# Local attention with scores and values in 64-row tiles, without zero padding, on eight Trainium2 cores

## The chip, the cores and the metric

The program runs on all 8 cores of one Trainium2 chip. Each core takes one row of the batch and computes it alone; nothing passes between cores. The time of a run is that of the slowest core, in device microseconds. Three timed runs of the kernel before gave 464.16, 465.19 and 465.91 us; their median, 465.19 us, is what a forecast is compared with. The trace comes from one profiled execution.

## The reference

The input x is 8 x 512 tokens x 128 features. It is normalised to xn, and two branches start from xn:

```python
xn = _layernorm(x)
s = _L0_attn_ref(xn, ...)          # chunks of 12 tokens, 24 keys, tanh soft cap
g = silu(_L0_ffn_ref(xn, ...))     # six layers
x = x + s * g

# one of the six layers of _L0_ffn_ref:
x = attn_layer(shift_tokens(x), Wqkv[i], ...) + x
x = ffn_layer(shift_tokens(x), ...) + x
# attn_layer: 16 heads of 64, l2-normalised and rotated q and k,
# windows of 32 queries that see 64 keys (own window and the one before):
sim  = einsum('bhwie,bhwje->bhwij', bq, bk2) * 8
attn = softmax(where(mask, -max, sim))
out  = einsum('bhwij,bhwje->bhwie', attn, bv2)
# then out @ Wo; ffn_layer: layernorm, W1 (128 to 682), gelu gate, W2
```

The change is in the two products of local attention, sim and out, and in the copies around them.

## The kernel before

A unit is one layer, one block of 128 tokens and one half (8) of the heads: 6 x 4 x 2 = 48 units. The program goes through slots, one for each unit, and in slot u it projects queries, keys and values of unit u (L302 to L304, three matmuls of split precision for each), normalises unit u-1, takes the scores of unit u-2 and the values of unit u-3, and copies the result of unit u-4 out. An even slot also runs the first part of a block's feed-forward network (variance, gates, up projection), an odd slot the rest (out projection L598, down projection L497, centring L626). The order on each engine is written by hand, one list for even and one for odd slots, and a list of single steps for the tail after slot 47; engines wait for one another by semaphores that count units. The chunk branch is spread over the slots: bias steps in slots 4 to 15, and three groups from slots 17, 27 and 37 on, each with scores (L374), a tanh and an exponential two slots on, values in two halves (L385, added by VectorE at L1228) and a projection (L558).

The eight PSUM banks are fixed: A, BB, VB for the projections, T0 and T1 for transposes, SC for scores, O for the values of local attention, C for the feed-forward part.

**Scores (L327).** A unit has 4 pairs of heads and 4 windows. The transposed queries qT hold each window block-diagonally: 128 rows (two heads of 64), 64 columns (32 queries of the first head, 32 of the second), with zeros elsewhere. One matmul for a pair and a window takes these as weights and moves 64 keys of both heads; windows go to the upper or lower 64 partitions of bank SC in turn. A mask matmul (L517, score_masks) opens the bank with the mask and the scores are added to it. VectorE takes maxima (L1080) and differences (L1089) from the bank, ScalarE the exponential (L753), and the weights are transposed (L314) into T0.

**Values (L341).** The transposed weights pt hold two windows in 128 rows, likewise with zeros beside each block: ScalarE copies 64 partitions (L703), VectorE the other 64 (L1071). One matmul takes 128 x 64 values as weights and moves 64 columns into bank O, and ScalarE copies the bank to oT (L692, attention_out), which feeds the out projection.

ScalarE also copies transposed queries (L771, two copies of 64 partitions) and keys (L780) out of T1 and T0. In its hand-written order attention_out is the first work of an even slot, and in an odd slot it stands behind the square of the keys (L843). In the tail a table load (L937, L942) and the last copies stand in a fixed order with it.

## Time and profile before

| what | us |
|---|---|
| median of 3 runs (464.16 to 465.91) | 465.19 |
| the profiled execution | 463.92 |
| its span on the slowest core | 462.1 |
| busy: TensorE (PE) | 432.3, 94% |
| busy: VectorE (DVE) | 415.0, 90% |
| busy: ScalarE (ACT) | 392.2, 85% |
| busy: GpSimd (POOL) | 330.0, 71% |

The span runs from the first to the last instruction on a core; the rest of the execution's time lies around it. PE is a stream of matmuls, PEld its weight loads, which run beside it. The trace keeps two records for each fp32 matmul, so 16 matmuls stand as x32 in a timeline. In a row of a timeline the duration runs to the end of the last instruction of a group, and the next row may start a little before that, since instructions overlap. What stands in brackets at a row's end is the idle time before it and whom the engine waited for. The granted clock (PEclk) is given as a share of full speed; over the whole span it is 0.99 on this core.

### The profile page before, as it was taken

To read this page: it belongs to the slowest core of one execution; us is meant where nothing else is said; L and a number is where in the kernel's file an instruction comes from. 1 tells how busy PE (TensorE), PEld (TensorE's weight loads), DVE (VectorE), ACT (ScalarE), POOL (GpSimd) and SP (SyncE) were. 2 spreads that over 40 slices of the span, in tenths; PEclk is the share of its full clock that TensorE was granted. 3 is DMA by queue.
4 is the path that set the end of the run, shared out by engine and by line. 5 is a ranking of instruction groups with operands and counts; after the bars stand their busy time and mean duration, and the time that the engine had idled before them with its cause. 6 is when DMAs were issued, how large, how long until landed. Compare 5 with 4: busy or idle time off the path is not lost.

```text
span 462.1 us, 15177 instructions; the slowest of 8 cores (458.1 to 462.1 us)
## 1 busy us (share of the span) xinstructions
PE 432.3 (94%) x5826; PEld 363.8 (79%) x5826; DVE 415.0 (90%) x744; ACT 392.2 (85%) x834; POOL 330.0 (71%) x312
## 2 busy tenths in 40 slices
PE   2787999999999999999999999899999999999984
PEld 1466788888888888888888888788888878888873
DVE  4877999999999998999999999999999999999873
ACT  3468899889999989988988998879989978888864
POOL 4866988858877956977876888768788867467210
PEclk9998999999999999999999999999999999999997
DMA  6862100512120512220322120231311001310000
GB/s 164 264 200 77 42 24 20 162 48 70 56 60 21 160 49 69 56 58 18 113 96 70 56 58 19 62 126 40 107 43 34 26 25 30 117 44 22 17 7 18
DMA packets 15295, 31.73 MB, mean 69 GB/s; under 512 B 2220, under 2 KB 6264, under 8 KB 14584
## 3 DMA queue, kind: packets, MB, share of 16 engines
q1 hardware_dynamic: 15224, 30.76, 22.4%
q8 instruction: 48, 0.79, 0.7%
q14 instruction: 23, 0.19, 0.1%
HBM read 18.39 MB, written 0.56 MB: 41 GB/s over the span
## 4 chain that ended last, share of the span: by engine, by line
PE 56%; ACT 19%; DVE 15%; issue 7%; DMA 2%; SPq 0%; ACTq 0%; DVEq 0%
PE ps L314 9%; PE ps L327 7%; PE ps L341 6%; PE ps L302 6%; PE ps L598 6%; PE ps L304 5%; PE ps L303 5%; PE ps L351 4%; ACT qT L771 3%; DVE rprod L1165 3%; DVE ssq L1108 2%; PE ps L497 2%; ACT L878 2%; ACT sq L843 2%; ACT kT L780 2%
## 5 line engine op out<-in xcount | busy, mean ns | idle before, releaser
L1165 DVE TENSOR_TENSOR rprod<-ps,tab 128x1024 f32<-128x1024 f32 x96 | 117.0, 1220 | 11.9 <-PE ps L304 7.9
L1299 POOL TENSOR_TENSOR qs<-rprod 128x512 f32<-128x512 f32 x96 | 122.4, 1290 | 0.1
L1335 POOL TENSOR_TENSOR pr<-pr,rinv 128x512 f32<-128x512 f32 x48 | 50.1, 1043 | 99.8 <-DVE rinv L1103 99.8
L1315 POOL TENSOR_TENSOR qs<-qs,rr 128x512 f32<-128x512 f32 x96 | 98.1, 1043 | 5.5 <-ACT rr L761 5.0
L302 PE MATMUL ps<-wh,xl 128*128 128x512 f32 x144 | 66.8, 464 | 8.1 <-DVE cob L1228 3.6
L327 PEld LDWEIGHTS ps<-kT,qT 128*64 128x64 f32 x1536 | 49.5, 139 | 17.7 <-issue 14.2
L327 PE MATMUL ps<-kT,qT 128*64 128x64 f32 x1536 | 56.1, 227 | 3.5 <-ACT kT L780 3.4
L314 PE MATMUL ps<-con,qs 128*128 128x128 f32 x384 | 58.6, 276 | 0.4 <-DVE pt L1071 0.4
L1108 DVE TENSOR_REDUCE ssq<-sq 128x16 f32<-128x1024 f32 x48 | 58.3, 1214 | 0.7
L304 PE MATMUL ps<-wh,xh 128*128 128x512 f32 x144 | 58.2, 404 | 0.0
L303 PE MATMUL ps<-wl,xh 128*128 128x512 f32 x144 | 58.0, 403 | 0.0
L771 ACT COPY qT<-ps 64x512 f32<-64x512 f32 x96 | 55.5, 578 | 0.6
L341 PE MATMUL ps<-pt,vsh 128*64 128x64 f32 x768 | 49.8, 228 | 1.0 <-issue 0.9
L341 PE MATMUL ps<-pt,vnat 128*64 128x64 f32 x768 | 47.6, 222 | 0.0
L314 PEld LDWEIGHTS ps<-con,qs 128*128 128x128 f32 x384 | 45.3, 143 | 2.5 <-issue 0.7
L598 PE MATMUL ps<-oT,wo 128*128 128x128 f32 x384 | 47.0, 276 | 0.3 <-ACT oT L692 0.2
L341 PEld LDWEIGHTS ps<-pt,vsh 128*64 128x64 f32 x768 | 39.3, 137 | 9.3 <-issue 6.9
L598 PEld LDWEIGHTS ps<-oT,wo 128*128 128x128 f32 x384 | 44.8, 192 | 0.6 <-ACT oT L692 0.6
L351 PE MATMUL ps<-fn,w 128*128 128x128 f32 (+1 forms) x288 | 40.9, 281 | 1.6 <-DVE fn L1038 1.6
L302 PEld LDWEIGHTS ps<-wh,xl 128*128 128x128 f32 x144 | 27.8, 193 | 16.2 <-issue 8.4
L341 PEld LDWEIGHTS ps<-pt,vnat 128*64 128x64 f32 x768 | 39.4, 138 | 0.0
L703 ACT COPY pt<-ps 64x512 f32<-64x512 f32 x48 | 27.8, 580 | 12.3 <-PE ps L314 12.1
(134 smaller groups left out, 965.4 us busy)
## 6 DMA issues: line engine op xcount, KB each, us to landing
vsh<-vnat SPq DMA_DIRECT2D x48, 192.0 KB, 2.4
raw<-in_Wqkv SPq DMA_DIRECT2D x5, 1536.0 KB, 9.4
wo<-in_Wo SPq DMA_DIRECT2D x6, 512.0 KB, 3.6
vsh<-vnat SPq DMA_DIRECT2D x36, 64.0 KB, 2.2
w<-in_W SPq DMA_DIRECT2D x6, 341.0 KB, 3.3
raw<-in_Wqkv SPq DMA_DIRECT2D x6, 256.0 KB, 7.6
w<-in_W SPq DMA_DIRECT2D x6, 192.0 KB, 2.6
rot<-in_rotary SPq DMA_DIRECT2D x1, 704.0 KB, 8.6
```

The costliest lines, as they stand in the source:

```text
L302: nc.tensor.matmul(dst, al, bh, start=True, stop=False)
L303: nc.tensor.matmul(dst, ah, bl, start=False, stop=False)
L304: return nc.tensor.matmul(dst, ah, bh, start=False, stop=True)
L314: last = nc.tensor.transpose(ps[:, dst, m * P:(m + 1) * P], src[:, m * P:(m + 1) * P], ident)
L327: last = nc.tensor.matmul(ps[strip:strip + DH, SC, col:col + DH], qT[:, u % 2, hp, w], kT[:, hf, hp, tb * P + w * WIN:tb * P + w * WIN + D ...
L341: last = nc.tensor.matmul(ps[e * DH:(e + 1) * DH, O, hp * P:(hp + 1) * P] .rearrange("p (a w i) -> p a w i", a=2, w=2)[:, :, wlo, :], v[:, ...
L598: last = nc.tensor.matmul(ps[:, ff_bank(first), 0:P], wo[:, p, :], oT[:, p, :], start=(p == 0), stop=(p == HP - 1))
L771: last = nc.scalar.copy(heads_apart(u, e), ps[e * DH:(e + 1) * DH, T1, :] .rearrange("p (g i) -> p g i", i=WIN))
L1108: nc.vector.tensor_reduce(ssq[:], sq[:].rearrange("p a (h d) -> p (a h) d", d=DH), AX_X, ALU.add).then_inc(ts["squares_summed"], 1)
L1165: return nc.vector.tensor_tensor(prod[:, :, j, :].rearrange("p c (h d) -> p c h d", d=DH), ps[:, bank, :].rearrange("p (h d) -> p h d", d= ...
L1299: nc.gpsimd.tensor_tensor(qs[:, u % 2, j].rearrange("p (h s d) -> p h s d", s=2, d=HALF), prod[:, 0, j].rearrange("p (h s d) -> p h s d", ...
L1315: nc.gpsimd.tensor_tensor(q3, q3, rr[:, 8 * j:8 * j + 8].unsqueeze(2).broadcast_to([P, 8, DH]), ALU.mult).then_inc(ts["normed"], 1)
```

## The change

The scores become 32 matmuls of 64 rows and 32 columns: one head, one window, 64 moving keys. The two heads of a pair take the upper and the lower 64 rows of the array, and each writes 32 partitions of its own in bank SC, at w % 2 * 64 + e * 32. The queries then need no block diagonal: qT is a plain transposed copy of 128 partitions, one copy instead of two.

The values become 32 matmuls of 64 rows and 64 columns with 32 moving columns. The two row halves (a = 0, 1) are different windows and would write the same partitions, so they go to two banks: SC, after the scores have been read from it, and O. The transposed weights pt are one copy of 128 partitions on ScalarE; VectorE's copy goes. attention_out reads 256 columns of each bank in one instruction.

Since bank SC now has two uses, the mask matmul of a unit waits for heads_copied of the unit before, and the values wait for maxima_subtracted of the unit whose scores stand in the bank. In odd slots attention_out moves on ScalarE from behind the keys' square to the place between the queries' and the keys' copies. The cleared areas at the start shrink. The order of PE and of the tail stays, but for VectorE's copies that go.

On PE, the opening of an odd slot's second part, before (maskb the mask, gx and w the down projection, kT and qT keys and queries):

```order
L517 MATMUL ps<-maskb,identb 128x512 [waits t_maxima_subtracted]
L497 MATMUL ps<-gx,w 128x128 [waits t_w2_in,t_hidden_ready]
L497 MATMUL ps<-gx,w 128x128 x2
L302 MATMUL ps<-wh,xl 128x512 [waits t_gates_gelu,t_weights_left,t_values_copied]
L303 MATMUL ps<-wl,xh 128x512
L304 MATMUL ps<-wh,xh 128x512
L327 MATMUL ps<-kT,qT 64x64 [waits t_turned_keys_copied,t_turned_queries_copied]
L327 MATMUL ps<-kT,qT 64x64 x15
```

and after:

```order
L515 MATMUL ps<-maskb,identb 128x512 [waits t_heads_copied,t_maxima_subtracted]
L494 MATMUL ps<-gx,w 128x128 [waits t_w2_in,t_hidden_ready]
L494 MATMUL ps<-gx,w 128x128 x2
L296 MATMUL ps<-wh,xl 128x512 [waits t_gates_gelu,t_weights_left,t_values_copied]
L297 MATMUL ps<-wl,xh 128x512
L298 MATMUL ps<-wh,xh 128x512
L322 MATMUL ps<-kT,qT 32x64 [waits t_turned_keys_copied,t_turned_queries_copied]
L322 MATMUL ps<-kT,qT 32x64 x31
```

The places are the same; the mask has one more wait, for heads_copied, and the scores are 32 tiles.

On ACT, the start of an odd slot, before (pr the weights, gs and rr the norms, sq squares):

```order
L753 ACTIVATE pr<-pr 128x512 [waits t_maxima_subtracted]
L771 COPY qT<-ps 64x16x32 [waits t_scores_ready,t_queries_turned]
L771 COPY qT<-ps 64x16x32
L780 COPY kT<-ps 128x4x128 [waits t_keys_turned]
L758 ACTIVATE gs<-gs 128x16 [waits t_squares_bounded]
L761 ACTIVATE rr<-gs 128x16 [waits t_normed,t_norms_log]
L843 ACTIVATE sq<-ps 128x512 [waits t_squares_summed,t_keys_projected]
L692 COPY oT<-ps 128x512 [waits t_attention_projected,t_heads_ready]
```

and after:

```order
L748 ACTIVATE pr<-pr 128x512 [waits t_maxima_subtracted]
L763 COPY qT<-ps 128x512 [waits t_scores_ready,t_queries_turned]
L689 COPY oT<-ps 128x2x4x64 [waits t_attention_projected,t_heads_ready]
L771 COPY kT<-ps 128x4x128 [waits t_keys_turned]
L753 ACTIVATE gs<-gs 128x16 [waits t_squares_bounded]
L756 ACTIVATE rr<-gs 128x16 [waits t_normed,t_norms_log]
L835 ACTIVATE sq<-ps 128x512 [waits t_squares_summed,t_keys_projected]
L839 ACTIVATE sq<-ps 128x512 [waits t_queries_rotated]
```

One of the queries' copies is gone, and oT stands ahead of the keys' copy instead of behind the keys' square.

On PE in the tail, the last mask before (gated is the chunk branch's factor, oT and wo the out projection):

```order
L489 MATMUL ps<-con,gated 128x128 [waits t_queries_squared,t_queries_rotated,t_gated]
L517 MATMUL ps<-maskb,identb 128x512 [waits t_maxima_subtracted]
L327 MATMUL ps<-kT,qT 64x64 [waits t_turned_keys_copied,t_turned_queries_copied]
L327 MATMUL ps<-kT,qT 64x64 x15
L497 MATMUL ps<-gx,w 128x128 [waits t_w2_in,t_hidden_ready]
L497 MATMUL ps<-gx,w 128x128 x2
L598 MATMUL ps<-oT,wo 128x128 [waits t_keys_rotated,t_keys_squared,t_wo_in,t_heads_copied]
```

and after:

```order
L486 MATMUL ps<-con,gated 128x128 [waits t_queries_squared,t_queries_rotated,t_gated]
L515 MATMUL ps<-maskb,identb 128x512 [waits t_heads_copied,t_maxima_subtracted]
L322 MATMUL ps<-kT,qT 32x64 [waits t_turned_keys_copied,t_turned_queries_copied]
L322 MATMUL ps<-kT,qT 32x64 x31
L494 MATMUL ps<-gx,w 128x128 [waits t_w2_in,t_hidden_ready]
L494 MATMUL ps<-gx,w 128x128 x2
L596 MATMUL ps<-oT,wo 128x128 [waits t_keys_rotated,t_keys_squared,t_wo_in,t_heads_copied]
```

Nothing moves, but the mask waits for heads_copied, which the out projection four rows below it already waited for.

The diff, cut to its core:

```diff
-    qT = sb("qT", [P, 2, 4, 4, 2, WIN])
+    qT, zeros = sb("qT", [P, 2, 4, P]), sb("zeros", [P, D])
...
-    pt = sb("pt", [P, 4, 2, 2, 2, WIN])
+    pt = sb("pt", [P, 4, 2, 2, WIN])
...
-                    strip = w % 2 * DH
-                    col = (hp * 2 + w // 2) * DH
-                    last = nc.tensor.matmul(
-                        ps[strip:strip + DH, SC, col:col + DH], qT[:, u % 2, hp, w],
-                        kT[:, hf, hp, tb * P + w * WIN:tb * P + w * WIN + DH],
-                        start=False, stop=True, skip_group_check=True, tile_position=(0, strip))
+                    for e in range(2):
+                        rows, strip = e * DH, w % 2 * DH + e * WIN
+                        col = (hp * 2 + w // 2) * DH
+                        last = nc.tensor.matmul(
+                            ps[strip:strip + WIN, SC, col:col + DH],
+                            qT[rows:rows + DH, u % 2, hp, w * WIN:(w + 1) * WIN],
+                            kT[rows:rows + DH, hf, hp, tb * P + w * WIN:tb * P + w * WIN + DH],
+                            start=False, stop=True, skip_group_check=True, tile_position=(rows, strip))
...
-                    for e in range(2):
-                        v = vnat[:, b % 2] if wlo else vsh[:, b % 3]
-                        h = hf * 8 + hp * 2 + e
-                        last = nc.tensor.matmul(
-                            ps[e * DH:(e + 1) * DH, O, hp * P:(hp + 1) * P]
-                            .rearrange("p (a w i) -> p a w i", a=2, w=2)[:, :, wlo, :],
-                            v[:, h * DH:(h + 1) * DH], pt[:, hp, wlo, e],
-                            start=True, stop=True, skip_group_check=True, tile_position=(0, e * DH))
+                    for a in range(2):
+                        for e in range(2):
+                            rows = a * DH
+                            v = vnat[rows:rows + DH, b % 2] if wlo else vsh[rows:rows + DH, b % 3]
+                            h, col = hf * 8 + hp * 2 + e, (hp * 2 + wlo) * WIN
+                            last = nc.tensor.matmul(
+                                ps[e * DH:(e + 1) * DH, SC + a, col:col + WIN],
+                                v[:, h * DH:(h + 1) * DH], pt[rows:rows + DH, hp, wlo, e],
+                                start=True, stop=True, skip_group_check=True, tile_position=(rows, e * DH))
...
                 after(pe, "maxima_subtracted", u - 2)
+                after(pe, "heads_copied", u - 3)
...
-                pe.wait_ge(ts["lower_weights_copied"], u - 3 + 1)
-                pe.wait_ge(ts["upper_weights_copied"], u - 3 + 1)
+                pe.wait_ge(ts["turned_weights_copied"], u - 3 + 1)
                 pe.wait_ge(ts["values_copied"], u - 3 + 1)
                 pe.wait_ge(ts["values_shifted"], shifts(u - 3 + 1))
                 after(pe, "heads_copied", u - 3)
+                after(pe, "maxima_subtracted", min(u - 2 + 1, NU))
...
-            nc.scalar.copy(oT[:, hf * 4:hf * 4 + 4, :].rearrange("p a n -> p (a n)"),
-                           ps[:, O, :]).then_inc(ts["heads_copied"], 1)
+            nc.scalar.copy(oT[:, hf * 4:hf * 4 + 4, :].rearrange("p g (a n) -> p a g n", a=2),
+                           ps[:, SC:O + 1, 0:2 * P].rearrange("p a (g n) -> p a g n", n=DH)).then_inc(
+                               ts["heads_copied"], 1)
...
-            nc.scalar.copy(keys_apart(0), ps[0:DH, T0, :].rearrange("p (g i) -> p g i", i=WIN)).then_inc(
-                ts["lower_weights_copied"], 1)
+            nc.scalar.copy(pt[:].rearrange("p g w e i -> p (g w e i)"), ps[:, T0, :]).then_inc(
+                ts["turned_weights_copied"], 1)
...
-            for e in range(2):
-                last = nc.scalar.copy(heads_apart(u, e), ps[e * DH:(e + 1) * DH, T1, :]
-                                      .rearrange("p (g i) -> p g i", i=WIN))
-            last.then_inc(ts["turned_queries_copied"], 1)
+            nc.scalar.copy(qT[:, u % 2].rearrange("p a n -> p (a n)"), ps[:, T1, :]).then_inc(
+                ts["turned_queries_copied"], 1)
...
             else:
                 turned_queries(act, u - 2)
+                attention_out(act, u)
             turned_keys(act, u - 2)
...
             nc.scalar.activation(sq[:, 1, :], ps[:, BB, :], ACT.Square).then_inc(ts["keys_squared"], 1)
-            if slot % 2 == 1:
-                attention_out(act, u)
...
-            weights_copied_on_vector(dve, u)
...
-        nc.gpsimd.memset(vsh[:, 0, :], 0.0).then_inc(ts["zeros_set"], 1)
-        nc.gpsimd.memset(qT[:], 0.0).then_inc(ts["zeros_set"], 1)
-        nc.gpsimd.memset(pt[:], 0.0).then_inc(ts["zeros_set"], 1)
+        nc.gpsimd.memset(vsh[0:WIN, 0, :], 0.0).then_inc(ts["zeros_set"], 1)
+        nc.gpsimd.memset(zeros[:], 0.0).then_inc(ts["zeros_set"], 1)
```

## Rows read from the trace of the kernel before

**Rows 1.** the page's first part: engine, busy us, share, instructions

```profile
PE 432.3 (94%) x5826; PEld 363.8 (79%) x5826; DVE 415.0 (90%) x744; ACT 392.2 (85%) x834; POOL 330.0 (71%) x312
```

**Rows 2.** windows: length; busy us (instructions) of PE, PEld, DVE, ACT, POOL; PEclk

```profile
235.30:245.40 10.10, 10.10 (x115) 8.50 (x116) 9.71 (x19) 9.85 (x20) 6.60 (x7) 1.00 0.15 45
```

**Rows 3.** timeline, slot 27, ACT, PE: start, us, instruction, [wait before]

```profile
243.87 1.16 ACT L771 COPY qT<-ps 64x512 f32<-64x512 f32 x2
245.05 0.59 ACT L780 COPY kT<-ps 128x512 f32<-128x512 f32 x1
...
245.06 0.39 PE L517 MATMUL ps<-maskb,identb 128*128 128x512 bf16 x1
```

**Rows 4.** timeline, slot 29, ACT then PE

```profile
262.11 1.16 ACT L771 COPY qT<-ps 64x512 f32<-64x512 f32 x2
...
262.47 0.39 PE L517 MATMUL ps<-maskb,identb 128*128 128x512 bf16 x1
```

**Rows 5.** timeline, PE's small matmuls; table by shape: busy us, mean ns

```profile
238.29 0.39 PE L517 MATMUL ps<-maskb,identb 128*128 128x512 bf16 x1
238.61 1.15 PE L327 MATMUL ps<-kT,qT 128*64 128x64 f32 x32
...
162.42 0.80 PE L374 MATMUL ps<-q,kc 64*32 64x48 f32 x64
...
197.62 0.95 PE L385 MATMUL ps<-probs,vs 24*64 24x48 f32 x32
...
233.69 0.49 PE L558 MATMUL ps<-cob,cw 128*128 128x192 f32 x2
...
L558 PE MATMUL ps<-cob,cw 128*128 128x192 f32 x6 | 1.5, 327 | 0.0
```

**Rows 6.** waits (us, times, longest), then timeline of slot 21: DVE, PE

```profile
PE ps L302 <- DVE cob L1228: 3.6, 6, 1.5
...
195.85 0.69 DVE L1071 COPY pt<-ps 64x512 f32<-64x512 f32 x1
198.13 0.58 DVE L1048 TENSOR_TENSOR X<-ps,X 64x128 f32<-64x128 f32 x2
...
195.74 1.95 PE L598 MATMUL ps<-oT,wo 128*128 128x128 f32 x16
201.17 0.47 PE L302 MATMUL ps<-wh,xl 128*128 128x512 f32 x1 [0.67 <-DVE cob L1228]
```

**Rows 7.** timeline of the start, ACT then PE; one window

```profile
35.78 0.59 ACT L780 COPY kT<-ps 128x512 f32<-128x512 f32 x1
...
36.51 1.97 PE L327 MATMUL ps<-kT,qT 128*64 128x64 f32 x32 [3.06 <-ACT kT L780]
...
44.75 1.15 PE L327 MATMUL ps<-kT,qT 128*64 128x64 f32 x32 [0.31 <-ACT kT L780]
...
48.23 0.63 PE L314 MATMUL ps<-con,qs 128*128 128x128 f32 x4 [0.45 <-DVE pt L1071]
...
36.50:38.40 1.90, 1.89 (x32) 1.79 (x32) 1.10 (x1) 1.89 (x5) 1.59 (x2) 0.50 0.59 156
```

**Rows 8.** timeline of the tail, ACT then PE

```profile
430.36 0.57 ACT L692 COPY oT<-ps 128x512 f32<-128x512 f32 x1
435.13 0.58 ACT L780 COPY kT<-ps 128x512 f32<-128x512 f32 x1
437.56 0.57 ACT L692 COPY oT<-ps 128x512 f32<-128x512 f32 x1
...
429.47 0.38 PE L517 MATMUL ps<-maskb,identb 128*128 128x512 bf16 x1
431.37 0.66 PE L314 MATMUL ps<-con,pr 128*128 128x128 f32 x4 [0.23 <-POOL pr L1335]
433.63 0.60 PE L314 MATMUL ps<-con,qs 128*128 128x128 f32 x4
...
438.18 2.05 PE L598 MATMUL ps<-oT,wo 128*128 128x128 f32 x16
```

More of the change, by code:

```diff
@@ L169, in local_semaphores @@
              "maxima_subtracted exponentials weights_summed inverse_sums weights_ready weights_turned "
-             "lower_weights_copied upper_weights_copied heads_ready heads_copied stream_zero stream_lower "
+             "turned_weights_copied heads_ready heads_copied stream_zero stream_lower "
              "stream_upper tokens_rounded tokens_left eps_set masks_ready weights_rounded weights_left "
@@ L276, in weight_parts @@
         return [(l, 2 * slots.index(i)), (l, 2 * slots.index(i) + 1)] if l < DEPTH and i in slots else []
-    def heads_apart(u, e):
-        return qT[e * DH:(e + 1) * DH, u % 2].rearrange("p a w e i -> p (a w) e i")[:, :, e]
     def head(m):
@@ L295, in group_at @@
         return gr if 0 <= gr < NG and at == step else None
-    def keys_apart(a):
-        return pt[a * DH:(a + 1) * DH].rearrange("p g w e a i -> p (g w e) a i")[:, :, a]
     def tensor(pe):
@@ L617, in turn_keys @@
                 pe.wait_ge(ts["normed"], 2 * (u - 1) + 2)
-                after(pe, "lower_weights_copied", u - 3 + 1)
-                after(pe, "upper_weights_copied", u - 3 + 1)
+                after(pe, "turned_weights_copied", u - 3 + 1)
                 turn(T0, qs[:, (u - 1) % 2, 1]).then_inc(ts["keys_turned"], 1)
@@ L699, in weights_copied @@
             after(act, "heads_ready", u - 3)
-            if u == 3:
-                act.wait_ge(ts["zeros_set"], 4)
-                act.wait_ge(cs["zeros_stored"], 16 * 2)
-            nc.scalar.copy(keys_apart(0), ps[0:DH, T0, :].rearrange("p (g i) -> p g i", i=WIN)).then_inc(
-                ts["lower_weights_copied"], 1)
+            nc.scalar.copy(pt[:].rearrange("p g w e i -> p (g w e i)"), ps[:, T0, :]).then_inc(
+                ts["turned_weights_copied"], 1)
     def biases_copied(act, slot):
@@ L767, in turned_queries @@
             after(act, "scores_ready", u - 1)
-            if u == 0:
-                act.wait_ge(ts["zeros_set"], 4)
-            for e in range(2):
-                last = nc.scalar.copy(heads_apart(u, e), ps[e * DH:(e + 1) * DH, T1, :]
-                                      .rearrange("p (g i) -> p g i", i=WIN))
-            last.then_inc(ts["turned_queries_copied"], 1)
+            nc.scalar.copy(qT[:, u % 2].rearrange("p a n -> p (a n)"), ps[:, T1, :]).then_inc(
+                ts["turned_queries_copied"], 1)
     def turned_keys(act, u):
@@ L1062, in gated_up @@
             last.then_inc(ts["hidden_ready"], 1)
-    def weights_copied_on_vector(dve, u):
-        if has(u - 3):
-            dve.wait_ge(ts["weights_turned"], u - 3 + 1)
-            after(dve, "heads_ready", u - 3)
-            if u == 3:
-                dve.wait_ge(ts["zeros_set"], 4)
-                dve.wait_ge(cs["zeros_stored"], 16 * 2)
-            nc.vector.tensor_copy(keys_apart(1),
-                                  ps[DH:, T0, :].rearrange("p (g i) -> p g i", i=WIN)).then_inc(
-                                      ts["upper_weights_copied"], 1)
     def maxima(dve, u):
@@ L1237, in vector @@
         normalised(dve, b)
-        weights_copied_on_vector(dve, NU)
         maxima(dve, NU)
@@ L1250, in vector @@
         inverse_sums(dve, NU + 1)
-        weights_copied_on_vector(dve, NU + 1)
         residual(dve, b - 1)
         normalised(dve, b + 1)
-        weights_copied_on_vector(dve, NU + 2)
         gated_output(dve, b)
@@ L1377, in sync @@
         sp.dma_start(w2[:], t["W2"][0]).then_inc(ts["w2_in"], 16)
-        sp.wait_ge(ts["zeros_set"], 4)
-        zeros = pt[:].rearrange("p g w e a i -> p (g w e a i)")
-        sp.dma_start(vpad[0:CCH], zeros[0:CCH, 0:D]).then_inc(cs["zeros_stored"], 16)
-        sp.dma_start(vpad[CCH + S:BT + CCH], zeros[0:BT - S, 0:D]).then_inc(cs["zeros_stored"], 16)
+        sp.wait_ge(ts["zeros_set"], 3)
+        sp.dma_start(vpad[0:CCH], zeros[0:CCH]).then_inc(cs["zeros_stored"], 16)
+        sp.dma_start(vpad[CCH + S:BT + CCH], zeros[0:BT - S]).then_inc(cs["zeros_stored"], 16)
         for slot in range(SLOTS):
```

## The prediction

> **What bounds the kernel now.** I read the page's first part first: TensorE (PE) is busy 94% of the span, VectorE (DVE) 90%, ScalarE (ACT) 85% [rows 1]. Then the table by windows: over one odd and one even slot, 10.1 us, PE has no idle time and ACT has 0.25 us of it [rows 2]. So in the middle of the program a change counts by what it does to PE's own time, or by a wait that it puts in front of PE. The timelines say where PE waits at all: at the start, in a few slots with chunk work, and in the tail. One thing matters more than the share of ACT: in the stretch from an even slot's values to the next odd slot's mask matmul ACT works without a break, so whatever is put behind ACT there has no slack.
>
> **The tiles themselves.** Scores: 16 matmuls of 128 rows by 64 columns become 32 of 64 by 32, and the trace counts two PE records for each fp32 matmul, so 32 records become 64. L558 gives the price of a column: two records take 0.49 us, one lasts 0.327, so 192 columns stream in 0.163 us, 0.85 ns each [rows 5]. A record of 64 columns then lasts 0.327 - 128 x 0.85 ns = 0.22. The 32 records of the scores take 1.15 us [rows 5], so (1.15 - 0.22)/16 = 58 ns for a pair of tiles that sit beside each other in the array. Afterwards four tiles sit beside each other, and there are again 16 rounds of 64 moving columns; streamed at L558's rate a round is 54 ns. I take that, a gain of 16 x 4 ns = 0.06 us for a stage. Values: again 16 rounds, now of 32 moving columns but with the same 64 weight columns; I count no gain. Other bounds: L374 runs 64 records of 64 x 32 tiles in 0.80 us, so such records need no more than 0.80/64 = 12.5 ns each; at that rate the scores would take 0.35 us less (48 x 0.35 = 17 us in all, the end on the good side). L385, whose row groups follow one another in the program, takes (0.95 - 0.22)/31 = 23.5 ns a record, with the same 0.22 for its last; 64 at that rate are 1.7 us, +0.57 for each of 96 stages, +55 us, the bad end. I take the middle reading since rounds of four are nearest to what L327 does now, with columns streamed at the rate of L558.
>
> A rule of the Trainium skill speaks against this: "TensorE: Matmul & The Clock Gate", Part 1, says that from one matmul's start to the next it is never less than about 25 ns, however few columns there are. By that 64 records are 1.6 us, an estimate. Row L374 with 12.5 ns a record does not agree, for tiles that run beside each other, so I hold to the row.
>
> Of the 48 score stages I let only those of odd slots gain: in even slots the ACT chain above reaches the odd mask no earlier. 18 full odd slots x 0.06 = **-1.1**.
>
> **The shared bank.** The values now write the bank of the scores too, so the mask matmul, which opens the next unit's scores, waits for the copy of the values out of it (oT). In slot 27 the mask starts at 245.06 and oT stands behind the squares that follow the queries' and keys' copies [rows 3]. The copy is moved ahead of the keys, and the queries' two copies (1.16) become one (0.59): 243.87 + 0.59 + 0.58 + 0.14 = 245.18, where 0.14 is what lies between the end of a copy (35.78 + 0.59 = 36.37) and the matmul behind it at 36.51 [rows 7]. That is 0.12 after the present start. Behind the mask on PE stand the down projection, the value projection and the scores, so all of them slide. Thirteen odd slots from 17 on without a group's exponential are of this kind: 13 x 0.12 = **+1.6**. In the three slots with an exponential of the chunk branch ACT is later: in slot 29 the queries' copy starts at 262.11, giving 263.42 against a mask at 262.47 [rows 4], 0.95; three times **+2.85**. The odd slots before 17 come out at 0.02 each, nothing. The keys' copy is not late: one copy less and one copy more stand ahead of it. In even slots the copy of the values is ACT's first work, over 2 us ahead of the mask. The other new wait, of the values for the subtracted maxima, has over 1 us to spare in full slots.
>
> **ACT and DVE relief.** ACT loses one 0.58 copy in each unit, DVE one of 0.69. Where PE has no gap this buys nothing. It buys something where PE waits for DVE: six times, 3.6 us, longest 1.5, for the chunk values' additions [rows 6]. In slot 21 the copy at 195.85 goes, but the addition of the attention, now at 198.13, can't start before the out projection ends at 195.74 + 1.95 = 197.69 [rows 6], so 0.4 of the 0.67 goes; slot 41 repeats it. The longest wait gives 0.69. The other three are 0.8 together; I take half. 0.8 + 0.7 + 0.4 = **-1.9**; what is late next is the out projection. No gain at all or all of 3.6 are the ends.
>
> **The start.** PE's scores at 36.51 wait 3.06 us for the keys' copy, behind two copies of queries [rows 7]: 0.58 earlier. At 44.75 PE waits 0.31 for the same and at 48.23 0.45 for DVE's half of pt: both go. 0.58 + 0.31 + 0.45 = **-1.35**. Behind the long wait PE's granted clock is 0.50 of full speed, and those scores take 1.97 instead of 1.15 us. With a shorter wait that may be avoided: between 0 and twice the 0.82 of the scores (the transposes behind them stand in the same stretch), and I take a little under half, **-0.75**. The smaller fills at the start lie beside a load that ends later, so nothing.
>
> **The tail.** There ACT's order stays and its chain is what PE waits for, so the new wait bites twice. The mask at 429.47 now waits for oT at 430.36 + 0.57, so 431.07. Mask and scores take 238.61 + 1.15 - 238.29 = 1.47 [rows 5], so the turned weights' transposes start at 432.5 instead of 431.37: 1.1 late [rows 8]. The keys' transposes at 433.63 slide to 434.7 and end 0.60 later at 435.3; ACT's keys copy, now at 435.13, starts at 435.35, 0.2 late in spite of the copy saved, and oT at 437.56 becomes 437.78, ending 438.35. The last mask waits for that, and only then come scores and the down projection, which stood before it: 438.35 + 0.14 + 1.4 + 0.6 = 440.5 for the out projection, which is now at 438.18: **+2.3**. If ACT is free earlier it is 1.5; if the first delay passes in full, 3.5.
>
> Sum: -1.1 + 1.6 + 2.85 - 1.9 - 1.35 - 0.75 + 2.3 = +1.65. The profiled execution took 463.92 us (a span of 462.1 and 1.8 around it), so 465.6; it stands 1.27 below the median of 465.19, and on the median's footing the forecast is **466.8 us**. A measurement of this kernel can hardly tell less than 0.5%, 2.3 us, from no change.
>
> **Rivals.**
> *R1, slower: the copy of the values becomes the pace.* It now reads two banks, 256 columns of each, and no row shows such a copy. One instruction of 512 columns is 0.57 us [rows 8]; two instructions are 1.16 [rows 3]. Anything above the row stands in front of PE in each of the 16 odd slots from 17 on, as ACT's chain starts from PE's values and nothing catches it up. It decides from 0.15 us (2.4 us). Halfway, 0.29: 16 x 0.29 + 2 x 0.3 in the tail = 5.2, so 472. For it: no slack in rows 2. Against: the same count of columns, one instruction.
> *R2, faster: PE's gaps are there but hidden.* Ends of matmuls are modelled, with a tail of some 0.2 us, so a wait below that does not show. If each of 32 full slots hides 0.15 us of waiting for the copies that go, 32 x 0.15 = 4.8 less and with the sum 462; with the half clock gone and the scores at 54 ns in even slots too, 460.5. For it: DVE at 90% loses 33 us, ACT at 85% 28 us. Against: the first matmuls of a stage start without a step in the rows.
> *R3, far slower: the row tiles take turns.* All four score tiles write one bank, on different partitions. L374's two row halves write two banks, so no row shows two row tiles in one. If the halves of the rows alternate, the scores need 32 rounds instead of 16, +0.93 x 48 = 45, so 510.
> The Trainium skill has this as a rule: "TensorEngine Tiling (Array Packing)", Restrictions and Gotchas, says that different row tiles cannot be in the same PSUM bank at once. No run here shows it yet.
> *R4, no change: the edits do not reach PE.* If ACT comes to the odd masks early enough and the relief is as idle as PE's gapless rows say, start and tail cancel (-1.35 + 2.3): 465 to 466.
>
> **How the numbers follow.** Forecast 42%, its own range 463 to 470 (the ends of the start, the relief and the tail): faster 0.02, same 0.24, slower 0.16. R1 23%, slower. R2 20%, faster. R3 4%, slower. R4 11%: same 0.09, faster 0.02. Together faster 0.24, same 0.33, slower 0.43. The range 461 to 474 leaves out the lower half of R2 and R3 with the upper part of R1, together under 0.2.
>
> **What would show it.** The score stage as 64 records in 1.08 to 1.16 us, values as 64 in about 1.15; R3 would show near 2.1. The odd mask of slot 27 with a short wait for oT, and one near 0.95 in slots 19, 29 and 39; R1 shows an oT copy well above 0.58. The six waits for the chunk values' additions shrink to about 1.7. The start shows scores at about 35.9. In the tail the last two masks wait for oT and the out projection stands 2.3 us further from the mask before. I am wrong if steady slots change in length without such a wait, if the odd slots' waits come to more than 8 us or vanish, or if the tail loses nothing.

## The result and the profile after

The changed kernel took 475.5 us as the median of four runs (470.44, 474.52, 521.74 and 476.47), against 465.52 for the kernel before, which was run a fourth time; the ratio of the two is 1.0183, with an interval of 1.0097 to 1.027. A repeat on another occasion gave 471.65 and 1.0118 (1.0068 to 1.0168). So the change makes the kernel one to two per cent slower. The forecast of 466.8 us was wrong: 475.5 lies above its range of 461 to 474, and the repeat lies inside the range, but not near the forecast. A run such as the one of 521.74, in which the cores of one die run at a lower clock, is left out of every ratio here.

The profiled execution of the changed kernel took 470.44 us, 6.5 more than that of before (463.92). The first part of its page and its instruction queue (packets, MB, share), then the instruction queue of the kernel before:

```profile
span 468.6 us, 21220 instructions; the slowest of 8 cores (458.9 to 468.6 us)
PE 435.7 (93%) x8898; PEld 366.1 (78%) x8898; DVE 399.0 (85%) x696; ACT 364.6 (78%) x786; POOL 327.0 (70%) x311
q8 instruction: 72, 1.18, 1.0%
...
q8 instruction: 48, 0.79, 0.7%
```

Two of its cores (span, mean granted clock):

```profile
core 1: 458.9 us, clock 0.994
...
core 7: 468.6 us, clock 0.968
```

Against [rows 1] PE's own busy time rose by 3.4 us on the slowest core (some of it at a lower clock), VectorE's fell by 16 and ScalarE's by 28. The row that counts is the queue of instructions: 72 fetches of 16 KB, where the kernel before has 48. And the cores differ by ten microseconds among themselves, though each does the same work: core 1 is as fast as the faster cores of the kernel before, which were at 458.1 to 458.6.

What core 0 and core 1 did in slot 9, in PE's timeline (start, duration, in brackets the idle time before), and behind them core 0 of the kernel before:

```profile
85.52 1.09 PE L322 MATMUL ps<-kT,qT 64*32 64x64 f32 x63
89.17 0.21 PE L322 MATMUL ps<-kT,qT 64*32 64x64 f32 x1 [2.55 <-issue]
...
83.84 1.09 PE L322 MATMUL ps<-kT,qT 64*32 64x64 f32 x63
86.18 0.21 PE L322 MATMUL ps<-kT,qT 64*32 64x64 f32 x1 [1.24 <-issue]
...
88.18 1.15 PE L327 MATMUL ps<-kT,qT 128*64 128x64 f32 x32
```

Of the 64 score records 63 run, and the last stands alone, after 2.55 us of idle time on one core and 1.24 on the other. It waits for no engine ("issue"), and it uses the same tiles as the others (ps, kT, qT). It stands at the same instruction on every core, with 0.4 to 2.7 us in brackets. Counted as what the whole stage takes longer than its usual 1.10 us this is 0.6 to 2.9, and the ranges of such waits below are counted in this way. Core 0's windows show what follows (length, busy us of five engines, then PEclk, DMA share, GB/s):

```profile
86.00:88.00 2.00, 0.61 (x44) 0.46 (x34) 0.91 (x1) 0.11 (x1) 2.00 (x3) 1.00 0.90 351
88.00:90.00 2.00, 0.83 (x7) 0.69 (x7) 0.58 (x1) 0.00 (x0) 1.19 (x1) 1.00 0.04 13
90.00:92.00 2.00, 2.00 (x13) 2.00 (x12) 1.00 (x3) 1.56 (x3) 0.00 (x0) 0.60 0.03 8
92.00:94.00 2.00, 2.00 (x41) 1.78 (x39) 0.25 (x1) 0.00 (x0) 0.00 (x0) 0.55 0.48 131
94.00:96.00 2.00, 2.00 (x94) 1.72 (x72) 1.92 (x6) 1.38 (x4) 0.00 (x0) 1.00 0.00 0
```

After the idle stretch the granted clock is 0.60 and 0.55 for four microseconds, near the lower of its two levels. Core 1, idle for 1.24 us, kept 1.00. The DMA share says what was going on when PE ran dry: up to 88 us the engines were 90% busy, behind it 4%. The view of the DMA queues of core 0, first of the 9.5 us up to the point at which PE runs dry, then of the 1.3 behind:

```profile
q1 hardware_dynamic: 112, 1.38, 46.4%
raw<-in_Wqkv SPq DMA_DIRECT2D x1, 1536.0 KB, 10.0
vsh<-vnat SPq DMA_DIRECT2D x1, 192.0 KB, 8.9
...
q1 hardware_dynamic: 173, 0.44, 89.4%
q8 instruction: 1, 0.02, 4.3%
```

In the first stretch there is no instruction fetch at all; the next layer's weights, 1.5 MB in one load, take 10.0 us to land, and with them a small copy of values (8.9 instead of the median of 2.5). The fetch comes at 86.8 us, when most of the load is through.

The times of single fetches, read from the same view in windows of 0.05 us, tie the wait to this. On core 0 the fetch at 86.8 comes 10.6 us after the one ahead of it, where neighbours between 44 and 120 us stand 4.3 to 6.5 us apart. On the eight cores this gap is 8.2 to 10.6 us, and on each of them PE goes on 2.4 to 2.7 us after the late fetch. The four cores with a gap of 10.0 or more are idle for 2.1 to 2.7 us, the four with 8.2 to 9.0 for 0.4 to 1.2. In the kernel before the same load brings gaps of 9.4 us and more, and PE does not wait in slot 9. But its 48 blocks have to last 9.6 us each on average, and the 72 of the changed kernel 6.5.

Where the changed kernel's time lies can be read from the distance between the mask matmuls of successive slots (L517 before, L515 after). (The median core below is that of the six cores in which all 48 masks are on record, taken for each stretch by itself.) With each stretch taken from the core that is fastest in it, they add up to 456.4 before and 456.8 after: next to no change. On the median core slot 9 alone takes 12.9 instead of 10.3 us, up to 14.9; slot 17 takes 11.1 instead of 10.6, up to 13.9. Cores 3 and 7 take 12.7 us in slot 3 and 9.05 in slot 48, at a lower clock, where the other cores of the same kernel take 10.8 and 7.52. The program's time is that of the slowest of eight cores, so it collects the worst of these.

### The profile page after: what moved, and what is told of

Its sections match the earlier page's. It is cut to its first block, busy times and chain, and to the rows that moved or that the text cites. A ratio compares the mean times of both kernels' runs of the same rounds, so it can differ in the third digit from the quotient of the medians.

```text
span 468.6 us, 21220 instructions; the slowest of 8 cores (458.9 to 468.6 us)
## 1 busy us (share of the span) xinstructions
PE 435.7 (93%) x8898; PEld 366.1 (78%) x8898; DVE 399.0 (85%) x696; ACT 364.6 (78%) x786; POOL 327.0 (70%) x311
## 4 chain that ended last, share of the span: by engine, by line
PE 74%; DVE 13%; ACT 7%; issue 3%; DMA 1%; POOL 0%; SPq 0%; DVEq 0%; ACTq 0%
PE ps L308 12%; PE ps L322 9%; PE ps L596 9%; PE ps L339 8%; PE ps L296 7%; PE ps L298 6%; PE ps L297 6%; PE ps L348 6%; PE ps L494 4%; DVE rprod L1144 3%; PE ps L515 2%; DVE ssq L1087 2%; PE ps L623 2%; DVE cob L1206 1%; DMA raw<-in_Wqkv 1%
## 5 line engine op out<-in xcount | busy, mean ns | idle before, releaser
L322 PEld LDWEIGHTS ps<-kT,qT 64*32 64x32 f32 x3072 | 45.7, 108 | 16.4 <-issue 13.6
L322 PE MATMUL ps<-kT,qT 64*32 64x64 f32 x3072 | 53.7, 219 | 5.1 <-issue 2.7
L339 PE MATMUL ps<-pt,vsh 64*64 64x32 f32 x1536 | 49.6, 223 | 0.9 <-DVE pr L1068 0.8
L339 PEld LDWEIGHTS ps<-pt,vsh 64*64 64x64 f32 x1536 | 41.5, 136 | 9.3 <-issue 7.5
L339 PE MATMUL ps<-pt,vnat 64*64 64x32 f32 x1536 | 48.7, 220 | 0.0
L596 PEld LDWEIGHTS ps<-oT,wo 128*128 128x128 f32 x384 | 47.3, 201 | 0.6 <-ACT oT L689 0.6
L698 ACT COPY pt<-ps 128x512 f32<-128x512 f32 x48 | 28.1, 586 | 23.8 <-PE ps L308 23.6
L339 PEld LDWEIGHTS ps<-pt,vnat 64*64 64x64 f32 x1536 | 41.8, 137 | 0.0
L1076 DVE TENSOR_REDUCE smt<-pr 128x8 f32<-128x512 f32 x48 | 32.7, 681 | 9.5 <-ACT pr L748 9.5
L1059 DVE TENSOR_REDUCE mx<-ps 128x8 f32<-128x512 f32 x48 | 32.7, 682 | 8.6 <-PE ps L322 8.4
```

The costliest lines, as they stand in the source:

```text
L322: last = nc.tensor.matmul(ps[strip:strip + WIN, SC, col:col + DH], qT[rows:rows + DH, u % 2, hp, w * WIN:(w + 1) * WIN], kT[rows:rows + DH ...
L339: last = nc.tensor.matmul(ps[e * DH:(e + 1) * DH, SC + a, col:col + WIN], v[:, h * DH:(h + 1) * DH], pt[rows:rows + DH, hp, wlo, e], start ...
L596: last = nc.tensor.matmul(ps[:, ff_bank(first), 0:P], wo[:, p, :], oT[:, p, :], start=(p == 0), stop=(p == HP - 1))
```

## Experiments

**The load in pieces.** First theory: the small tiles use up instructions faster, so that a fetch falls due in the 10 us of a weight load and stands behind it.

```diff
-                if u % UNITS_PER_LAYER == 0 and l + 1 < DEPTH:
-                    sp.dma_start(raw[:], t["Wqkv"][l + 1]).then_inc(ts["projections_in"], 16)
+                if k < 3 and l + 1 < DEPTH:          # k = u % UNITS_PER_LAYER
+                    for part in (2 * k, 2 * k + 1):  # 256 KB each, a semaphore for each pair
+                        sp.dma_start(halves(raw, None, part), t["Wqkv"][l + 1, :, o:o + S])
```

> The changed kernel with each later layer's projection weights loaded in three pieces of 0.5 MB, one a slot, instead of one load of 1.5 MB. Theory (PE's instruction fetch waits behind the weight load): the waits inside the scores of slot 9 (0.6 to 2.9 us on every core of the changed kernel, put down to issue) and before the centring of slot 17 (up to 2.1) fall under 0.3 us on all cores, the half clock behind them goes, and the time falls by 3 to 5 us from the 470 to 476 of the changed kernel. Rival (the small tiles use up instructions faster than they are fetched, load or no load): the wait inside the scores stays, here or in another slot, and the time stays within 1 us. Second rival (the loss is the waits for the bank, all the rest is chance): no change either, and the waits move about at random.

Measured: 467.03 us (464.52 to 470.44, 10 runs), 1.001 (0.9967 to 1.0052) of the kernel before. PE's timeline on core 0 in slot 9:

```profile
84.14 1.10 PE L322 MATMUL ps<-kT,qT 64*32 64x64 f32 x64
85.17 0.66 PE L308 MATMUL ps<-con,pr 128*128 128x128 f32 x4
```

The DMA queues of that core over the same 10 us:

```profile
q8 instruction: 2, 0.03, 1.4%
raw<-in_Wqkv SPq DMA_DIRECT2D x4, 256.0 KB, 4.2
vsh<-vnat SPq DMA_DIRECT2D x2, 192.0 KB, 3.1
```

The 64 records stand together, two fetches come through in the ten microseconds that had none, and the copies of values land in 3.1. On the eight cores the gap between fetches is now 6.0 to 7.7 us. Slot 9 takes 10.28 us on all cores and slot 17 10.6; in slot 17 the centring takes 0.58 to 0.69 instead of 0.49 on three cores. The load was split and spread over three slots, and no matmul was touched: the theory holds, the rivals fall.

**The load at another time.** If the load sets the place, a later load must move the wait. The first attempt issued it in the second unit of a layer:

```diff
-                if u % UNITS_PER_LAYER == 0 and l + 1 < DEPTH:
+                if u % UNITS_PER_LAYER == 1 and l + 1 < DEPTH:
```

> The changed kernel with the weight load still in one piece of 1.5 MB, but issued one slot later (second unit of a layer instead of the first). Theory (a fetch of 16 KB that falls due while the load fills the queues comes too late): the wait inside the scores of slot 9 goes, and waits put down to issue of 0.5 to 3 us appear on most cores about 9 us later, in slot 10 or 11, at another instruction; the time stays at 468 to 476. Rival (those scores themselves stall, whatever is loaded): the wait stays inside the scores of slot 9.

Measured: 466.99 us, 1.0057 (1.0024 to 1.0091). The wait stayed in the scores of slot 9, 0.6 to 2.2 us on seven of eight cores, as the rival said. But the load had hardly moved, from 79.2 to 77.8 us on core 0 and from 77.5 to 78.1 on core 1: the program's issue of the second unit's load follows the first's copies at once. So this run could not tell the theories apart. Its time is below that of the changed kernel; slot 17 waited on two cores only, which may be the reason. With `== 2` it could:

> The changed kernel with the weight load in one piece of 1.5 MB, issued two slots later in the program; in the run one slot later it left only some 0.6 us later than in the changed kernel, since the program's next issue there follows at once. Now it should leave near 89 us instead of 79. Theory (a fetch that falls due during the load comes too late): the wait inside the scores of slot 9 is gone on all cores; instead PE waits, put down to issue, for 0.5 to 4 us between 93 and 101 us at another instruction. Rival (the scores of slot 9 stall whatever is loaded): they still wait 0.6 to 2.9 us.

Measured: 470.27 us, 1.0064 (1.0026 to 1.0103). PE and the load's issue on core 5:

```profile
90.18 0.56 SPq L1378 DMA_DIRECT2D raw<-in_Wqkv  x1
...
86.18 1.10 PE L322 MATMUL ps<-kT,qT 64*32 64x64 f32 x64
...
97.85 0.44 PE L308 MATMUL ps<-con,qs 128*128 128x128 f32 x2
100.16 0.44 PE L308 MATMUL ps<-con,qs 128*128 128x128 f32 x2 [1.87 <-issue]
```

The scores of slot 9 are whole on every core, and a wait of 0.4 to 2.0 us stands in the queries' transposes between 96 and 100 us on six cores, none on the other two: in slot 10, beside the load, at an instruction that is no small tile. PE goes on 2.2 to 2.5 us after a late fetch there too. The wait belongs to the load and to where the next block of instructions begins.

**The changed kernel again**, beside that run:

> The changed kernel itself, on the same chip as the run beside it. Theory: again waits in the scores of slot 9 on all cores and before the centring of slot 17 on most; 470 to 476, some 1 to 2% above the kernel before, with more spread than the runs with the load in pieces (464.5 to 470). Rival (the 475.5 measured first was chance): 466 to 468.

Measured: 471.65 us, 1.0118 (1.0068 to 1.0168), with the wait in slot 9 on all cores (0.3 to 2.9) and before the centring of slot 17 on seven (0.6 to 2.5).

**Scores alone, values alone.** Each half of the change was put into the kernel before: the scores with one copy of the queries, nothing else; or the values in two banks with the waits that come with them, and block-diagonal queries in two copies as before.

> The kernel before with the scores alone in 64-row tiles (64 records for 32, one copy of the queries for two); values, their bank and all orders as before, so no mask waits for a copy. Fetch theory: half of the added instructions, some 60 fetches of 16 KB instead of 48 and 72; waits put down to issue next to the weight load on some cores, 0.5 to 2 us, fewer than in the changed kernel; the score stage 1.09 us instead of 1.15; time 464 to 469. Rival (the shared bank's waits bring the loss): no such wait, and the time is 1 to 3 us under the kernel before.

Measured: 464.7 us, 0.9964 (0.9931 to 0.9998). The page has 60 fetches, and the score stage 1.10 us. On seven cores a wait put down to issue, 0.3 to 2.6 us, stands beside the load in slot 33. Core 2:

```profile
300.88 0.55 PE L314 MATMUL ps<-con,pr 128*128 128x128 f32 x3
303.85 0.27 PE L314 MATMUL ps<-con,pr 128*128 128x128 f32 x1 [2.42 <-issue]
```

Its load there (KB, us to landing):

```profile
raw<-in_Wqkv SPq DMA_DIRECT2D x1, 1536.0 KB, 10.3
```

The fetch theory held, but for the size on two cores. By its time alone, 0.4% below the kernel before, the rival would do as well; it is the waits that speak against it.

> The kernel before with the scores alone in 64-row tiles and the weight loads in pieces. Theory (the waits of the run with the scores alone, 0.3 to 2.6 us beside the loads, are late fetches): they go, and the time is 2 to 4 us below that run, 460 to 463, near the best so far. Rival (in that run they were chance): 464 to 465 as it was.

Measured: 461.91 us, 0.9955 (0.9928 to 0.9983), with those waits gone. But against the kernel before this is 0.9955 after 0.9964, so the 2 to 4 us that the theory expected from it are not shown. Another wait, of about 0.6 us before the centring of slot 21 or 31 on four cores, is for VectorE's addition (L1048); on those cores the VectorE instruction ahead of it (L1121) takes 2.26 us instead of 1.02, and its cause was not tried.

> The changed kernel with the scores of the kernel before (block-diagonal queries, two copies, 32 records), the values in 64-row tiles in the two banks. Theory: 60 fetches instead of 72, single waits put down to issue of up to 1 us beside the loads, the mask's waits in slots 19, 29 and 39 a little longer than 0.71 since the queries are two copies (1.2 to 1.3), the tail as in the changed kernel; 466 to 471. Rival (the values' tiles are what starves the fetch): a wait of 1 us or more in slot 9 or 17 on all cores, 470 to 476.

Measured: 486.01 us, 1.0476 (1.0435 to 1.0516), far outside what either theory said. What the theory said of the fetches came: the page has 60, and single waits put down to issue of 0.65 to 0.86 us in brackets stand in slot 9 of one core and slot 17 of four. The waits of core 1 (us, times, longest):

```profile
PE ps L516 <- ACT oT L690: 17.7, 23, 2.2
```

Slot 25 of that core, ACT and then PE:

```profile
233.21 1.16 ACT L767 COPY qT<-ps 64x512 f32<-64x512 f32 x2
234.39 0.59 ACT L690 COPY oT<-ps 128x512 f32<-128x512 f32 x1
...
235.12 0.38 PE L516 MATMUL ps<-maskb,identb 128*128 128x512 bf16 x1 [0.56 <-ACT oT L690]
```

With two copies of the queries (1.16) ahead of the values' copy, the mask waits half a microsecond in every odd slot, and the pair of slots takes 18.37 us instead of 17.62, 23 times over. ScalarE's chain from the values to the mask is now the pace of the loop, the mechanism of the prediction's first rival, at a price that only this kernel pays. In the changed kernel, with one copy of the queries, the same wait is small, as the next run shows.

**The mask's wait.** In odd slots the values' copy is put ahead of the queries':

```diff
-                turned_queries(act, u - 2)
                 attention_out(act, u)
+                turned_queries(act, u - 2)
```

> The changed kernel with the copy of the values ahead of the queries' copy in odd slots. Theory (the mask's wait for the copy is a plain delay of PE): the waits of 0.71 us before the mask in slots 19, 29 and 39 fall to about 0.15, three slots of the 7.61 type return to 6.8 to 7.1, 1.5 to 2 us in all on every core; waits in slots 9, 17 and the tail stay. Rival (PE gets the time back before the scores, which then wait for the queries): a wait of the same size stands before the scores and nothing is gained.

Measured: 476.53 us (466.25 to 480.68, four runs), for which no ratio could be formed, so the time says nothing. The trace does. The masks of slots 26, 27 and 29 on core 1 of the changed kernel:

```profile
234.81 0.39 PE L515 MATMUL ps<-maskb,identb 128*128 128x512 bf16 x1
241.59 0.38 PE L515 MATMUL ps<-maskb,identb 128*128 128x512 bf16 x1
259.79 0.38 PE L515 MATMUL ps<-maskb,identb 128*128 128x512 bf16 x1 [0.74 <-ACT oT L689]
```

The same of this one:

```profile
235.61 0.39 PE L515 MATMUL ps<-maskb,identb 128*128 128x512 bf16 x1
242.33 0.39 PE L515 MATMUL ps<-maskb,identb 128*128 128x512 bf16 x1
260.05 0.38 PE L515 MATMUL ps<-maskb,identb 128*128 128x512 bf16 x1 [0.25 <-ACT oT L689]
```

Slot 26 takes 6.78 in the one and 6.72 in the other, so the plain odd slot's wait costs 0.06 to 0.08, though no row shows a wait there; the wait of slot 29 falls from 0.74 to 0.25, where 0.15 was expected. Nothing is lost again before the scores: the stretches from the mask of slot 16 to that of 47, each from its fastest core, add up to 2.5 us less.

**The tail.** First order: both copies of the values earlier on ScalarE, down and out projection ahead of the last mask and its scores.

```diff
         squared_features(act, b)
+        attention_out(act, NU)
...
-        exponentials_of(act, NU)
         attention_out(act, NU + 1)
+        exponentials_of(act, NU)
...
-(1, score_masks), (1, window_scores), (1, down_projection), (1, out_projection), ...
+(1, down_projection), (1, out_projection), (1, score_masks), (1, window_scores), ...
```

> The changed kernel with the tail alone in another order: the copies of the values ahead of ScalarE's other work there, the down and the out projection ahead of the last mask and scores. Theory (the two waits of PE for the copy in the tail, 1.6 and 1.7 to 2.0 us, cost time and bring the half clock on three of eight cores): both waits fall under 1 us, the last 43 us get 2 to 3 us shorter on every core and 5 on those that had the half clock there; the time falls by 2 to 4 us. Rival (the tail is governed by ScalarE's table loads and VectorE): the waits move to the scores or the transposes behind them and the tail changes by under 1 us.

Measured: 473.63 us, 1.0151 (1.0088 to 1.0215). PE on core 1 of the changed kernel:

```profile
426.56 0.38 PE L515 MATMUL ps<-maskb,identb 128*128 128x512 bf16 x1 [1.43 <-ACT oT L689]
434.08 0.38 PE L515 MATMUL ps<-maskb,identb 128*128 128x512 bf16 x1 [1.44 <-ACT oT L689]
436.19 1.95 PE L596 MATMUL ps<-oT,wo 128*128 128x128 f32 x16
```

And of this one:

```profile
433.89 1.98 PE L596 MATMUL ps<-oT,wo 128*128 128x128 f32 x16
435.71 0.38 PE L515 MATMUL ps<-maskb,identb 128*128 128x512 bf16 x1
439.88 1.11 PE L308 MATMUL ps<-con,pr 128*128 128x128 f32 x4 [2.77 <-POOL pr L1309]
```

Both mask waits go, and slot 47 takes 8.00 instead of 9.35 us; but the scores, now 2 us behind the projections, make the weights late, and PE waits 2.77 for them. From the mask of slot 47 to the end the median core takes 44.9 us instead of 42.8. The rival was right that the wait moves to the transposes; it grew by more than the 1 us that the rival allowed.

> The three edits together (load in pieces, copy ahead of the queries, other tail). Theory (each is a cause of its own): 6 to 9 us less than the changed kernel, 464 to 467, and no core above 462 us of span. Rival (the slowest core is set by chance stalls that none of them touches): still 469 to 474.

Measured: 465.55 us, 0.9965 (0.9925 to 1.0006): as much as the gain of the pieces and of the swap, less what this tail loses. One core's span, 463.0, is above the 462 that the theory allowed.

**The best version.** The pieces, the swap, and a tail in which only the down projection passes the last mask; scores and out projection keep their order.

> The changed kernel with the weight loads in pieces, the copy of the values ahead of the queries' copy in odd slots, and a third order of the tail: both copies of the values earlier on ScalarE, the down projection ahead of the last mask, and scores and out projection in their old order. Theory (fetch, mask waits and tail are separate causes): against the run with the load in pieces alone 2 us less in the slots and 2 to 2.5 in the tail, 462 to 463.5, about 0.7% under the kernel before. Rival (what is saved ahead of the tail only makes the tail wait longer): the tail's last 33 us grow by what was saved and the time stays at 465 to 467.

Measured: 460.27 us (459.28 to 466.33, 12 runs), 0.9897 (0.9867 to 0.9926), below both kernels and below the forecast for it. From the mask of slot 47 to the end the median core takes 41.2 us instead of 42.8; the growth that the rival named stayed out.

**What the pieces give the kernel before:**

> The kernel before with the weight loads in pieces, nothing else. Theory (the fetch stall is a cost that the small tiles bring, since they need half as many 16 KB fetches again): the kernel before has only single waits of 0.5 to 0.8 us of this kind, on some cores, so the time falls by under 1 us, 464 to 466. Rival (the load in one piece costs any kernel of this kind the same): it falls by 3 us or more, and the small tiles themselves are then the loss of some 4 us.

Measured: 464.59 us, 0.9975 (0.9943 to 1.0007). In the kernel before, three cores wait 0.5 to 0.6 us (in brackets, put down to issue) in slot 17; with the load in pieces these waits are gone, but the gain is not clear of no change. So the kernel before loses little to its 48 fetches. The small tiles with what they need (best, 460.27) stand 0.8% (0.9897/0.9975) below the old tiles with the same load in pieces, and the scores alone with the pieces stand between (461.91, on another occasion).

**More instructions without tiles.**

> The kernel before with four waits on semaphores that are long fulfilled ahead of each matmul of scores and values: 6144 instructions more on PE's queue, as many as the small tiles add, with the same matmuls. Fetch theory: if each is an instruction of its own, the fetches rise from 48 to about 72 and waits put down to issue of 0.5 to 3 us stand next to the weight loads of slots 9 and 17 on several cores; if the sequencer is the slower for it, the score and value stages themselves get longer than 1.15 us. Rival (only more matmul records bring the loss): the stages and the waits stay as before, 464 to 466.

Measured: 617.76 us. The page has 18249 instructions and 60 fetches, so of the four waits two became instructions of their own, 3072 in all. A score stage on core 0:

```profile
302.67 2.27 PE L331 MATMUL ps<-kT,qT 128*64 128x64 f32 x32
```

It took 1.15 us before; 32 more instructions made it 1.12 longer, 35 ns each. The whole program is 152 us longer, some 50 ns for each of the 3072. No wait of more than 0.4 us stands in slots 9 to 46. The run does not answer its question: with a program a third slower the same fetches come at a lower rate, and it cannot say what they would do at the old one.

## Why the prediction was wrong

The step that failed is "The tiles themselves". It priced the tiles as time on the array and asked whether 64 records can be issued in a stage, which L374 answered rightly: they can [rows 5]. It put what brings the instructions at nothing, without a word on it. With 32 more matmul records and 32 more weight loads in each of 96 stages there are 6144 more instructions, 24 more blocks of 256, which is the step from 48 to 72 fetches. None of the four rivals had this mechanism, so the range had no room for it. Its price was 2.6 us in slot 9 on the median core, half a microsecond in slot 17, and up to 4.6 and 3.3 on single cores, of which about two thirds is idle time and the rest the lower clock behind it. That the loss is this and not the rest was shown by the run with the load in pieces, 1.001 instead of 1.018 and 1.012. At 467.03 us that run lies on the forecast of 466.8, which is in part luck, as the terms below missed in both directions.

The Trainium skill describes the fetch on its page "Runtime: NRT & Kernel Launch", section "Instruction fetch mechanics": an engine's instructions come in blocks of 16 KB, 256 at a time, over a DMA queue of its own while the block before is executed, and the cost is mostly hidden. The trace agrees on the blocks (24 for 6144). On the cost it does not agree in slots 9 and 17, each beside a load of 1.5 MB, where up to 2.9 us were not hidden; beside the other three such loads no wait put down to issue is above 0.4 in this trace, and none above 0.9 in the repeat's.

The other steps, by their own terms:

- Scores and values. The score stage is 1.10 us instead of 1.15, the forecast 0.06 less; the values' 64 records take 1.13. R3, the row tiles in turns, did not come: four tiles, two row halves, write one bank in (1.10 - 0.22)/16 = 55 ns, where two tiles took 58. The Trainium skill's rule of 25 ns or more from start to start ("TensorE: Matmul & The Clock Gate", Part 1) would make the stage 1.6 us, an estimate; the trace has 1.10, 17 ns a record, and does not agree. The Trainium skill's rule that different row tiles cannot be in one PSUM bank at once ("TensorEngine Tiling (Array Packing)", Restrictions and Gotchas) left no trace either, with each tile on partitions of its own.
- The shared bank. Forecast 0.12 in a plain odd slot and 0.95 in slots 19, 29 and 39 against [rows 3, 4]. Measured 0.06 to 0.08 by the swap, and 0.82 to 0.9 as the even slot ahead of those takes 7.61 instead of 6.77. Sum forecast 4.45, measured some 13 x 0.07 + 3 x 0.87 = 3.5.
- The relief. The waits for the chunk values' additions, to be compared with [rows 6], on core 1:

```profile
PE ps L296 <- DVE cob L1206: 1.7, 6, 0.3
PE ps L515 <- ACT oT L689: 5.1, 5, 1.4
PE ps L322 <- ACT kT L771: 2.4, 1, 2.4
```

  1.7 us is what the prediction named, 1.9 less than on the same core before. Part of it is luck: the wait of 1.5 in slot 31 comes and goes from core to core (core 0 of the changed kernel still has it, 2.9 in all). In the kernel before it stands on four cores, on which VectorE's L1121 ahead of it takes 2.26 us; why is open.
- The start. The third row answers [rows 7]: 2.4 for 3.1, and the waits of 0.31 and 0.45 behind are gone. From the first instruction to the mask of slot 5 the median core takes 2.7 us less, and the fastest 2.0, forecast 2.1. The lower clock came all the same on six cores (0.50 to 0.64 from 36 to 40 us; before, all eight had 0.57 to 0.68), and not on cores 1 and 6. The other new wait, of the values for the subtracted maxima, which the prediction weighed only in full slots, shows here with 0.7 to 1.5 us on four cores, and in the tail with 0.49 on six.
- The tail. The second row holds the two waits of 1.4 and three of 0.74. On undisturbed cores the two slots of the tail are 2.7 longer and the rest 0.5 shorter, 2.2 against 2.3 forecast. But two cores met a lower clock right behind the first wait, and core 2 did at 440 to 444 us (0.59), which the prediction had not counted. On core 7, the first wait:

```profile
431.54 0.38 PE L515 MATMUL ps<-maskb,identb 128*128 128x512 bf16 x1 [1.43 <-ACT oT L689]
```

And the window behind it:

```profile
432.00:436.00 4.00, 4.00 (x78) 3.83 (x75) 2.08 (x5) 1.65 (x2) 1.88 (x2) 0.60 0.01 4
```

  Core 1 waited as long and kept the full clock. Whether a wait is followed by the lower clock is not settled by these runs beyond this: in slot 9 it was on the four cores idle for 2.06 us or more and not on the four idle for 1.24 or less, and in the tail it was after 1.43 on one core and not on another.

So the known terms came to about +0.3 us where nothing disturbs them (456.8 against 456.4), against +1.65 forecast, and a cost that no term named, with the lower clock behind waits, made the rest.

## What to carry to other kernels

Count instructions when a stage is cut into smaller tiles, not only their time on the engine: where the instruction queue's packets in the page rise by half, look for waits put down to issue beside the large loads, at one and the same instruction on all cores. Such a wait was cured here where the load is issued: in pieces of 256 KB, spread over slots, it gave 1 to 2% for the changed kernel, and nothing clear of noise for the kernel before, whose blocks of instructions last longer. A bank that gets a second user brings its copy into the loop: 0.57 us more of ScalarE's work ahead of that copy cost 0.75 us in each pair of slots.

## What was not expected of the hardware

One load of 1.5 MB held up a fetch of 16 KB and a copy of 192 KB alike (8.9 us to landing instead of 2.5), though the fetch has a queue of its own (q8) and only the copy shares the load's (q1). That they wait for the same DMA engines, which were 90% busy then, is likely and not shown. PE went on only 2.4 to 2.7 us after the late fetch. A wait on a semaphore that was long fulfilled cost PE 35 to 50 ns where it was an instruction of its own. And two row halves writing one bank on different partitions at once cost nothing that the trace shows.
